# Each rotation's matrix exponential in a PSUM bank and semaphores of its own, ahead of the first expert

## The edit

Each rotation `r` gets a bank (`exp_bank(r)`) and its own semaphores for products (`s_product`), straight copies (`s_straight`) and turned copies (`s_turned`). VectorE's joins and copies of squarings and ScalarE's copies of turned matrices become one instruction a rotation; all turned copies, the first included, are on ScalarE. Rotations 0 and 1 use the banks of the hidden products, and the first expert waits until both are finished. The norm's two outputs (`xn`, `xnh`) get a semaphore each, with the second in a step of its own. The later tiles' `cT` is loaded ahead of the first tile's `vbd`. The order of all four compute engines is new; TensorE's is shown up to the first experts.

```diff
+        def exp_bank(r):
+            return (pb[:, 0, 0:P], pb[:, 1, 0:P], pa[:, 2, 0:P])[r]
# sync
+            load_tiles(cT, ctx_t, 1, s_c)
             load_tiles(vbd, ctx_v, 0, s_v)
-            load_tiles(cT, ctx_t, 1, s_c)
# scalar
-            def square_transposed(k):
-                last = k == HALVINGS - 1
-                act.wait_ge(s_exp_ps, NROT * (SERIES + 2 * k + (1 if last else 2)))
-                rots = NROT - 1 if last else NROT
-                a.activation(um[:, k % 2, 0:rots, :].rearrange("p r n -> p (r n)"), pa[:, 0, 0:rots * P], ACT.Copy
-                             ).then_inc(s_exp_u, 1)
+            def series_turned(r):
+                act.wait_ge(s_product[r], JOINS + 1)
+                a.activation(um[:, 1, r, :], exp_bank(r), ACT.Copy).then_inc(s_turned[r], 1)
+            def square_turned(k, r):
+                act.wait_ge(s_product[r], JOINS + 2 * k + (2 if k == HALVINGS - 1 else 3))
+                a.activation(um[:, k % 2, r, :], exp_bank(r), ACT.Copy).then_inc(s_turned[r], 1)
# vector
-            def exp_square(k):
-                dve.wait_ge(s_exp_ps, NROT * (SERIES + 2 * k + 1))
-                if k < HALVINGS - 1:
-                    v.tensor_copy(tm[:, (k + 1) % 2].rearrange("p r n -> p (r n)"), pa[:, 2, 0:NROT * P]
-                                  ).then_inc(s_exp_t, 1)
...
+            def exp_square(k, r):
+                dve.wait_ge(s_product[r], JOINS + 2 * k + 2)
+                v.tensor_copy(tm[:, (k + 1) % 2, r, :], exp_bank(r)).then_inc(s_straight[r], 1)
# tensor
             def exp_square(k, r):
-                pe.wait_ge(s_exp_t, JOINS + k)
-                pe.wait_ge(s_exp_u, 2 + k)
-                pe.wait_ge(s_series_u, 1)
-                pe.wait_ge(s_d, 1)
+                pe.wait_ge(s_turned[r], k + 1)
...
             def exp_square_turn(k, r):
-                pe.wait_ge(s_exp_t, JOINS + 1 + k)
...
+                pe.wait_ge(s_straight[r], JOINS + 1 + k)
+                m.transpose(exp_bank(r), tm[:, (k + 1) % 2, r, :], ident[:, :]).then_inc(s_product[r], 1)
# hidden(0, 0, 0)
-                        pe.wait_ge(s_power, 2)
-                        pe.wait_ge(s_exp_u, 2)
+                        pe.wait_ge(s_turned[0], HALVINGS + 1)
+                        pe.wait_ge(s_turned[1], HALVINGS + 1)
```

More of the change, by code:

```diff
@@ L283, in build @@
         s_exp_ps = sem("s_exp_ps")
+        s_product = [sem(f"s_product{i}") for i in range(NROT)]
+        s_straight = [sem(f"s_straight{i}") for i in range(NROT)]
+        s_turned = [sem(f"s_turned{i}") for i in range(NROT)]
         s_power = sem("s_power")
-        s_exp_t = sem("s_exp_t")
         s_exp_u = sem("s_exp_u")
-        s_series_u = sem("s_series_u")
         s_poly = [sem(f"s_poly{i}") for i in range(GROUPS)]
@@ L727, in norm_t, with norm_high @@
                 act.wait_ge(s_yT_ps, u + 1)
[L728 to L731, removed]
+                a.activation(xn[:, u % 2, :], pa[:, 0, 0:T], ACT.Identity, bias=lnb[:, 0:1], scale=lng[:, 0:1]
+                             ).then_inc(s_xn, 1)
+            def norm_high(u):
+                act.wait_ge(s_params, 16)
+                act.wait_ge(s_yT_ps, u + 1)
+                after(act, s_h_ps, HF * E * (u - 1))
+                a.activation(xnh[:, u % 2, :], pa[:, 0, 0:T], ACT.Identity, bias=lnb[:, 0:1], scale=lng[:, 0:1]
+                             ).then_inc(s_xnh, 1)
             def route(u):
@@ L776, in _ @@
             query_heads(0, 3)
+            query_log()
+            query_rstd_later()
             causal_mask()
@@ L780, in _ @@
             softplus(0)
[L781 to L785, removed]
             transposed(1)
             query_heads(1, 0)
+            exp_power(0)
             query_heads(1, 1)
-            query_heads(1, 2)
-            exp_power(0)
+            exp_transposed(0)
+            gate_rows_of(0)
             transposed(2)
             transposed(3)
-            head_squares(0)
-            head_log(0)
-            head_rstd(0)
+            query_heads(1, 2)
             query_heads(1, 3)
+            exp_power(1)
+            exp_transposed(1)
+            decay(0)
             weights_high(0)
             weights_high(1)
+            least_normalizer(0)
             weights_high(2)
-            exp_transposed(0)
+            weights_high(3)
+            weights_high(4)
+            weights_high(5)
+            weights_high(6)
             gate_size(1)
@@ L803, in _ @@
             softplus(1)
+            head_squares(0)
+            series_turned(0)
+            series_turned(1)
+            series_turned(2)
+            gate_rows_of(1)
+            head_log(0)
+            square_turned(0, 1)
+            head_rstd(0)
+            square_turned(0, 0)
+            gate_rows_of(2)
+            query_heads(2, 0)
+            least_normalizer(1)
+            decay(1)
+            square_turned(1, 1)
             norm_log(0)
             norm_rstd(0)
[L806 to L809, removed]
+            square_turned(0, 2)
+            square_turned(1, 0)
             norm_t(0)
-            weights_high(3)
-            weights_high(4)
-            weights_high(5)
             gate_rows_of(3)
-            exp_transposed(1)
-            decay(1)
+            square_turned(2, 1)
+            square_turned(2, 0)
+            square_turned(1, 2)
+            query_heads(2, 1)
+            norm_high(0)
+            query_heads(2, 2)
+            query_heads(2, 3)
+            weights_high(7)
+            square_turned(3, 1)
+            square_turned(3, 0)
             decay(2)
             decay(3)
+            square_turned(4, 1)
+            square_turned(4, 0)
+            route(0)
             gelu(0, 0, 0)
             gelu(0, 0, 1)
-            gelu_abel(0)
+            gelu(0, 1, 0)
+            gelu(0, 1, 1)
+            square_turned(2, 2)
             head_squares(1)
[L823 to L827, removed]
             gelu(0, 2, 0)
             gelu(0, 2, 1)
-            query_heads(2, 2)
-            query_heads(2, 3)
+            gelu(0, 3, 0)
             query_heads(3, 0)
-            query_heads(3, 1)
-            gelu(0, 3, 0)
+            weights_t(0)
             gelu(0, 3, 1)
             gelu(0, 4, 0)
[L837 to L842, removed]
+            query_heads(3, 1)
             gelu(0, 4, 1)
@@ L845, in _ @@
             gelu(0, 5, 1)
-            square_transposed(1)
+            query_heads(3, 2)
+            head_squares(2)
+            gelu(0, 6, 0)
+            gelu_abel(0)
+            square_turned(3, 2)
+            gelu(0, 6, 1)
             norm_t(1)
-            gelu(0, 6, 0)
-            gelu(0, 6, 1)
-            square_transposed(2)
+            norm_high(1)
             gelu(0, 7, 0)
@@ L872, in _ @@
             norm_t(2)
+            norm_high(2)
+            head_squares(3)
             gelu(1, 6, 0)
@@ L888, in _ @@
             sums_t(1)
+            norm_t(3)
             gelu(2, 4, 0)
@@ L1365, in _ @@
+            head_picks(1)
+            query_stats(3)
+            query_stats(1)
+            query_moments(3)
+            query_stats(2)
+            tile_picks(0)
             gate_bias(0)
-            query_stats(3)
-            query_moments(3)
+            query_moments(2)
+            query_moments(1)
+            query_variance(1)
             series_term(1, 1)
-            log_gates(0)
-            gate_sums(0)
-            gate_values(0)
-            query_variance(1)
-            gate_peaks(0)
@@ L1374, in _ @@
-            decay_rows(0)
-            least_rows(0)
-            tile_picks(1)
             query_norm(1)
             query_norm(2)
+            chunk_picks(1)
+            log_gates(0)
+            series_term(0, 1)
+            gate_sums(0)
             query_norm(3)
-            decayed(0)
-            chunk_picks(1)
-            series_term(0, 1)
-            series_term(2, 1)
+            gate_values(0)
+            gate_peaks(0)
+            least_rows(0)
+            series_term(0, 2)
@@ L1384, in _ @@
+            series_term(2, 1)
+            decay_rows(0)
+            series_term(1, 2)
+            series_term(2, 2)
+            series_term(0, 3)
+            series_term(2, 3)
+            series_term(1, 3)
+            decayed(0)
+            pair_picks(1)
+            exp_join(1, 2)
+            tile_picks(1)
+            exp_join(1, 0)
+            gate_bias(1)
             negative_sums(0)
             head_sums(0)
+            exp_join(1, 1)
             largest_sums(0)
+            centred_heads(0)
@@ L1387, in _ @@
+            exp_join(0, 0)
             safe_sums(0)
-            centred_heads(0)
-            series_term(2, 2)
+            exp_join(0, 1)
+            log_gates(1)
+            exp_join(0, 2)
+            least_variance(0)
+            gate_sums(1)
             square_sums(0)
-            least_variance(0)
+            gate_values(1)
             head_variance(0)
-            series_term(1, 2)
+            exp_square(0, 1)
```

(236 more changed lines are left out.)

214 lines of the change are left out of this document (92 added, 122 removed).

## The program it belongs to

```python
# x, ctx: (128 sequences, 64 tokens, 128)
x = x + mlstm(layernorm(x), ctx, ctx)      # 4 heads, decay matrix exp(log_D - max), head norm
# second half, xn = layernorm(x) * gamma + beta:
abel_out = gelu(xn @ abel_w + abel_b)
w_dense  = top-2 softmax of (xn @ moe_gate_w + moe_gate_b)        # 8 experts
h        = gelu(xn @ ew1[e] + eb1[e])                             # 128 -> 256
moe_out  = sum_e w_dense[e] * (h @ ew2[e] + eb2[e])
for i in range(3):
    moe_out = moe_out @ expm(gens[i])                             # 128 x 128, the same for all tokens
gate = sigmoid(concat(abel_out, moe_out) @ gc_w + gc_b)
out  = x + abel_out * (1 - gate) + moe_out * gate
```

## Where the time went without the edit

| | before |
|---|---|
| time, median of 3 (us) | 110.02 (109.98 to 110.94) |
| profiled execution: time / span of its slowest core (us) | 109.37 / 107.5 |
| spans of the 8 cores (us) | 105.9 to 107.5 |
| TensorE matmul busy (us, share) | 99.8, 93% |
| VectorE / ScalarE / GpSimd busy (us) | 75.8 / 61.6 / 42.2 |
| share of the chain that ended last | TensorE 80%, VectorE 10%, issue 3%, GpSimd 3%, ScalarE 1% |

### One profiled run, no edit

The page is one execution under the profiler, slowest core; times in us unless marked ns, Lnnn a source line. Parts: engine busy times, 40 slices in busy tenths (PEclk is TensorE's granted clock), DMA queues, the critical chain, the costliest instruction groups (busy, mean ns, idle before and its releaser), DMA issues.

```text
span 107.5 us, 2606 instructions; the slowest of 8 cores (105.9 to 107.5 us)
## 1 busy us (share of the span) xinstructions
PE 99.8 (93%) x817; PEld 90.1 (84%) x817; DVE 75.8 (71%) x304; ACT 61.6 (57%) x165; POOL 42.2 (39%) x90
## 2 busy tenths in 40 slices
PE   6899999659989999999999999999999999999970
PEld 6898389545549997999999959999999999999950
DVE  5697999992498883796583767779739596267382
ACT  4065396858737898728348531836446654936440
POOL 8411300740940307985004844630877710540000
PEclk9999999955799999999999999999999999999998
DMA  2889999400000000000000000000000100010002
GB/s 61 213 224 239 321 302 332 188 6 3 0 0 6 0 0 0 6 0 0 3 0 6 3 0 0 0 0 6 0 3 0 54 4 0 0 49 0 6 33 65
DMA packets 2477, 5.73 MB, mean 53 GB/s; under 512 B 352, under 2 KB 1440, under 8 KB 2208
## 3 DMA queue, kind: packets, MB, share of 16 engines
q1 hardware_dynamic: 2464, 5.57, 17.3%
HBM read 5.05 MB, written 0.52 MB: 52 GB/s over the span
## 4 chain that ended last, share of the span: by engine, by line
PE 80%; DVE 10%; issue 3%; POOL 3%; ACT 1%; POOLq 0%; ACTq 0%
PE pb L1797 24%; PE pb L1781 7%; PE pb L1782 6%; PE pb L1783 6%; PE pa L1632 4%; PE pb L1621 3%; PE pa L1692 3%; PE pb L1716 2%; PE pa L1647 2%; PE pa L1758 2%; DVE xbd L1345 2%; PE pa L1706 2%; POOL hrs L457 2%; PE pa L1675 1%; PE pb L1586 1%
## 5 line engine op out<-in xcount | busy, mean ns | idle before, releaser
L746 ACT ACTIVATE hT<-pb,prm 128x256 f32<-128x256 f32 x64 | 27.6, 472 | 21.1 <-PE pb L1783 11.5
L1797 PE MATMUL pb<-w2s,hT 128*128 128x128 f32 x252 | 32.5, 275 | 0.0
L1797 PEld LDWEIGHTS pb<-w2s,hT 128*128 128x128 f32 x252 | 30.3, 191 | 0.0
L1288 DVE SCALAR_TENSOR_TENSOR acc<-pb,wr,acc 128x128 f32<-128x128 f32 x55 | 16.7, 345 | 6.5 <-PE pb L1797 6.3
L1781 PE MATMUL pb<-xnh,w1l 128*128 128x256 f32 x64 | 21.1, 330 | 0.0
L1783 PE MATMUL pb<-xnh,w1h 128*128 128x256 f32 x64 | 17.9, 280 | 0.0
L1782 PE MATMUL pb<-xnl,w1h 128*128 128x256 f32 x64 | 17.9, 280 | 0.0
L1781 PEld LDWEIGHTS pb<-xnh,w1l 128*128 128x128 f32 x64 | 12.1, 189 | 0.6 <-issue 0.2
L1782 PEld LDWEIGHTS pb<-xnl,w1h 128*128 128x128 f32 x64 | 12.2, 190 | 0.0
L1783 PEld LDWEIGHTS pb<-xnh,w1h 128*128 128x128 f32 x64 | 12.0, 188 | 0.0
L505 POOL TENSOR_TENSOR w1l<-w1f,w1h 128x256 fp32r<-128x256 f32 x8 | 6.1, 779 | 10.1 <-ACT w1h L702 10.1
(11 more groups left out here) (218 smaller groups left out, 204.6 us busy)
## 6 DMA issues: line engine op xcount, KB each, us to landing
w1f<-in_w SPq DMA_DIRECT2D x1, 1024.0 KB, 10.5
w2s<-in_w SPq DMA_DIRECT2D x1, 1024.0 KB, 14.9
vbd<-in_ctx_v SPq DMA_DIRECT2D x1, 792.0 KB, 13.9
xs<-in_x SPq DMA_DIRECT2D x1, 384.0 KB, 4.1
gmat<-in_gens SPq DMA_DIRECT2D x1, 384.0 KB, 5.6
cT<-in_ctx_t SPq DMA_DIRECT2D x1, 384.0 KB, 8.1
out<-res SPq DMA_DIRECT2D x3, 128.0 KB, 1.7
prm<-in_params SPq DMA_DIRECT2D x1, 287.0 KB, 10.6
```

The lines of the kernel that those rows point to most:

```text
L746: a.activation(hT[:, e % 2, f, :], pb[:, f, 0:T], ACT.Gelu, bias=b1[:, HF * e + f:HF * e + f + 1]).then_inc(s_h, 1)
L1288: ins = v.scalar_tensor_tensor(out=acc[:, par, c, :], in0=product, scalar=weight, in1=acc[:, par, c, :], op0=ALU.mult, op1=ALU.add)
L1797: ins = m.matmul(output_bank(t, e, c), hT[:, e % 2, f, P * c:P * c + P], w2s[:, HF * e + f, :], start=(f == 0), stop=(f == HF - 1))
```

## A guess before measuring

TensorE was taken to bound the kernel from the first expert product at 33.2 us nearly to the end, VectorE before it. 110.0 - 5.8 + 1.5 = 105.7 us, range 103.0 to 109.3.

## Measured

Run time went down by 1.1%.

| | before | after |
|---|---|---|
| time, median of 17 runs each (us) | 110.35 | 108.78 |
| ratio, 95% interval | | 0.9889 (0.985 to 0.9929) |
| profiled execution: time / span of its slowest core (us) | 109.37 / 107.5 | 109.30 / 107.4 |
| spans of the 8 cores (us) | 105.9 to 107.5 | 106.0 to 107.4 |
| TensorE matmul / VectorE / ScalarE busy (us) | 99.8 / 75.8 / 61.6 | 99.8 / 75.6 / 64.2 |

The kernel is 1.1% faster: about 1.2 us by the ratio, 1.6 us by the two medians; 4.3 us were forecast. The time lies in the forecast range, but the gain is between a quarter and two fifths of the forecast one.

What follows compares the result with a forecast made beforehand.

Steps and rivals of the forecast that it cites:

- The moved work: Expert stage: joins, turns, squarings and tile 2's scores leave, tile 1's values come in; net about 5.8 us less.
- 1.5 us later: First expert: waits for both finished rotations in its banks, so it starts at 34 to 35.5 us, 1.5 us later.
- some 7 us of new work: VectorE ahead of the first expert: four series terms, six joins and ten copies cut by rotation, some 7 us.
- 3.4 and 2 us of idle time: VectorE: 3.4 idle us between 24 and 30 us and about 2 more up to 33.
- The single piece: VectorE's joins and copies cut by rotation: estimated 0.3 us for each piece; one copy over three rotations takes 0.55 us.
- Products nearly free: TensorE before 33.2 us: VectorE bounds there, TensorE busy 4.02 of 6 us from 18 on, so products cost nearly nothing.
- 1.3 us were forecast: Five squarings in sequence ahead of the first expert: product, copy, turn, copy about 1.3 us each, 6 to 7 us together.
- The clock: Front: fuller TensorE should hold the clock, paying for part of the exponents' and logits' products that ran at half clock.
- The strongest way to the other side: Squarings queue behind the norm chain: steps over 2 us, first expert at 40 us or later, 111.5 us; slower 0.09.
- The context load: Loads: moving it shifts 1 us of transfer and hits nothing on the path.

Runs made afterwards that it cites:

- the first experiments: Four runs beside the kernel before (110.10 us): router's Tanh put back 107.15, Tanh added 112.29, three squarings 106.20, tile 2's scores moved 109.20 us.

## Afterwards

### Why the prediction was right about the direction and wrong about the size

The change moved 5.8 us of matrix exponentials and scores out of the expert stage, which TensorE bounds, to the front of the kernel, where TensorE was taken to be nearly free. The forecast was 5.8 us less in the stage against 1.5 us of later start: 105.7 us from 110.0, a gain of 4.3 us. The kernel went from 110.35 to 108.78 us, ratio 0.9889, a gain of 1.2 to 1.6 us. Two terms of the sum failed, and they are about equally large: a table load on ScalarE that was not in the sum (1.75 us), and the later start (3.15 us and not 1.5).

**The moved work: right.** On cores at full clock the stage from the second expert's hidden product to the last output takes 62.6 us where it took 67.9, so 5.3 us less.

**What stands on ScalarE ahead of the first expert: left out, the main cause of the shortfall that experiments show.** The forecast summed TensorE and VectorE and did not read ScalarE's new order. The router's Tanh now stood between the exponentials of the decay and the first Gelu. ScalarE loaded its function table for the Tanh and once more for the Gelu, where one load had stood. The Tanh so brought 1.28 us of load and 0.20 of its own, and TensorE stood idle for 1.63 us. From the first to the second expert's hidden product it took 3.0 to 3.2 us instead of 1.4, 1.75 us more in the mean. With the Tanh alone put back behind the first two Gelus the changed kernel took 107.15 us, 1.6 us less by the medians, 1.2 by the ratios, 1.3 by the median span of a core: about half of the missing gain. With a Tanh added at that place the kernel before took 112.29 us against 110.10. The Trainium skill states, in "ScalarE: Activation LUTs", section "What ACT_TABLE_LOAD costs", about 1283 ns for a load, and 1380 ns of drain besides. By the trace the load agrees, at 1283 ns; the drain does not show, as the Tanh starts 0.01 us after its load ends.

**The start of the first expert: the step "1.5 us later" was too small; that the start came at about the forecast time was luck.** It came at 35.0 us on the slowest core, within the forecast 34 to 35.5. But the step was measured from that core's 33.1 us, and it had lost time at half clock. Over the eight cores the first expert started at 32.2 us in the mean before and at 35.3 after: 3.15 us later. The forecast reached its 34 to 35.5 us through VectorE: some 7 us of new work there, less 3.4 and 2 us of idle time. The single piece was sized well (a copy took 0.28 us, 0.3 was estimated), but VectorE did not set the start: with six of the nine series terms made short, about 2 us less of its work, the first expert came no earlier. And the 3.4 us of idle time lay behind the norm's apply, where VectorE waited 3.28 us for the logits, and were those of one core; the others had 1.9 to 2.4. On the slowest core the norm's apply moved from 23.66 to 27.80 us, and tile 0's decayed scores already from 13.98 to 18.20.

**"Products nearly free" before the first expert: wrong; TensorE's own queue sets the later start, as far as the traces show.** The forecast took this from TensorE's 4.02 busy us between 18 and 24 on the slowest core. The other seven cores had 4.96 to 5.18, and from 24 to 30 us that same core had 6.00 of 6, the others 5.4 to 6.0. What the front had left was little idle time and the time lost at half clock: on core 6, from 18 us to the first expert, TensorE was busy 12.5 of 13.5 us at a mean clock of 0.75 before, and 16.5 of 17.3 us at full clock after. In the chain that ended last, with the Tanh put back, TensorE alone fills the time from 24.6 to 35 us on every core but for 0.1 to 1.0 us. The squarings became part of that queue: in the changed kernel rotation 1 took 2.65 us from one squaring to the next (22.83 to 33.43 us on core 5 for four steps), where 1.3 us were forecast, with other products standing between.

The other engines follow closely. With two squarings fewer in each rotation, 1.1 us less on TensorE, the first expert came 0.66 us earlier, and TensorE waited 0.58 us for the logits' bank instead. With three head copies and tile 2's scores moved away it came 0.25 us earlier, and TensorE waited 0.57 us for ScalarE's copies. With tile 0's attention put ahead of the joins (and the series terms short) it came 5 to 8 us later. So no single cut brings the start back. How the 3.15 us divide between the moved products and the late place of tile 0's attention stays open.

**The clock: right that it pays, only in part.** Before, every core had a stretch at half clock in the front (means of 0.96 to 0.98 for the eight cores); after, none of the eight has one there, and one of them has a stretch near 36 us. A typical core is hardly faster: the median span over cores and executions went from 106.6 us (nine executions of the kernel before, beside the first experiments) to 106.2 us. The slowest core of an execution went from 108.2 to 106.85 us in the median, and the time is the slowest core's. So most of the measured gain comes from cores that no longer fall behind. In the profiled execution the one slow core (107.4 us against 106.0 to 106.6) is the one that fell to half clock behind the table loads' hole.

The sum for a typical core: 5.3 less in the stage, 3.15 later start, 1.75 longer from the first expert's hidden product to the second's, which leaves 0.4 us; the fewer stragglers bring the rest.

**The strongest way to the other side came in part.** It had each step of the squarings over 2 us, the first expert at 40 us and the kernel at 111.5. A step did take 2.65 us, but beside other work of TensorE, and the first expert came at 35.3. With tile 0's attention moved ahead it came at 40.5 to 43.6 us, and the kernel took 115.06 us.

**The context load** ahead of the first values was said to hit nothing. No experiment undid it; tile 0's values moved from 14.86 to 19.55 us, after their scores, which came at 18.2.

### What to carry to other kernels

When work is moved ahead of a stage, read the new order of every engine that the stage's first result needs, and look for a function from another table among the last steps: one Tanh of 128x2 elements cost a kernel of 109 us 1.2 to 1.6 us here, as much as the whole change had gained. Before calling a stretch free for moved work, read how full the engine is there on every core: here TensorE was busy 5.4 to 6.0 of 6 us from 24 us on, and with 5.8 us of products moved into the front the next stage began 3.15 us later. Idle time of an engine is room only for work that may stand behind what the idle time waits for. And take start times from a typical core beside the slowest one, as the slowest may carry a stretch at half clock that the others do not.

### What was unexpected of the hardware

- A Tanh had no load behind a Gelu (36.19 us, before) and one of 1.28 us behind the Exp and Ln functions (34.81 us, after), with another one for the Gelu behind it.
- After the gap on TensorE, 1.5 to 1.6 us long on all eight cores, only one of them fell to half clock (2.4 to 1.2 GHz). That core had a span of 107.4 us; the others had 106.0 to 106.6.
- Three head copies (0.42 us each), a weight copy (0.42 us) and the scores of one tile are worth 2.05 us ahead of the first expert: 107.15 us with them there, 109.20 us with them among the first Gelus.
